# The last norm, the binarised weights, the up and the down product of a two-layer graph network as one stage

### Which function is being tuned?

```python
def _layernorm(x, axis=-1, eps=1e-05):
    m = jnp.mean(x, axis=axis, keepdims=True)
    v = jnp.var(x, axis=axis, keepdims=True)
    return (x - m) / jnp.sqrt(v + eps)

def _L1_ffn_ref(x, w1, b1, w2, b2):
    def _binarize(w):
        alpha = jax.lax.stop_gradient(jnp.mean(jnp.abs(w), axis=1, keepdims=True))
        bw = alpha * jnp.sign(w)
        return w + jax.lax.stop_gradient(bw - w)
    bw1 = _binarize(w1)
    h = jnp.einsum('bsd,hd->bsh', x, bw1) + b1
    h = jax.nn.gelu(h, approximate=False)
    bw2 = _binarize(w2)
    out = jnp.einsum('bsh,dh->bsd', h, bw2) + b2
    return out
...
x = x + _L1_gnn_ref(...) + _L1_mix_ref(xn[None], L1_mix_W_qkv, L1_mix_W_proj, L1_mix_b_proj)[0]
x = x + _L1_ffn_ref(_layernorm(x, axis=-1)[None], L1_ffn_w1, L1_ffn_b1, L1_ffn_w2, L1_ffn_b2)[0]
return x
```

### What was edited?

`phase_norm("n3")`, `phase_binarize`, `phase_up("u1")` and `phase_down("d1")` become one block, `phase_last`. `phase_out` adds its bias to the residual ahead of each chunk's products, and for "o1" it takes the norm's statistics (`bn_stats`) tile by tile after the second and the fourth chunk. In `phase_last` the 12 weight pieces are loaded, reduced to the sum of magnitudes (VectorE), replaced by their signs (ScalarE), turned and evacuated (ScalarE) between the token tiles of the norm. The activations are split into a high part (ScalarE, at the evacuation) and a low part (VectorE). Up and down are each two float32r products per block, high and low part against the signs. The magnitude of w1 is the scale of the Gelu activation; that of w2 is a row, spread over partitions by a store to and a load from device memory (`AL`), and multiplied in at the evacuation of the down product, in an operation ahead of the addition. Up runs by thirds of the tokens (418, 416, 416 columns), with the down product of the first three tiles between the second and last third. The bias of the down product is added to the residual ahead of its products, and the output is stored by token tile.

```diff
--- before.py
+++ after.py
@@ -156,6 +156,7 @@
         KS, VS = scratch("KS", (N, D)), scratch("VS", (N, D))
         DR = scratch("DR", (NQ, QE), F16)
         YS = scratch("YS", (NS * TS, D))
+        AL = scratch("AL", (8, 128))
         ptile = lambda ap: ap.rearrange("(t p) n -> p t n", p=P)
@@ -1230,7 +1231,9 @@
                                                     stage2[:, (u % 3) * 512:(u % 3) * 512 + wd],
                                                     ALU.mult).then_inc(s_ce, 1)
-        def phase_out(name, sides, nk, bias, residual):
+        half_stats = small[0:P, 0:12 * NT].rearrange("p (t n) -> p t n", t=NT)
+        def phase_out(name, sides, nk, bias, residual, stats=False):
@@ -1297,8 +1300,19 @@
                             nc.vector.tensor_tensor(lo[:, :, at], x[:, :, at], hi[:, :, at].bitcast(F32),
                                                     ALU.subtract).then_inc(s_xl, 1)
                     dve.wait_ge(s_b, 16)
+                    def stats_of(c, t):
+                        nc.vector.bn_stats(half_stats[:, t, (c // 2) * 6:(c // 2) * 6 + 6],
+                                           tokC[:, t, (c // 2) * 512:(c // 2) * 512 + 512])
                     for c in range(NC):
                         dve.wait_ge(s_r[c], 32)
+                        chunk = tokC[:, :, c * CW:(c + 1) * CW]
+                        nc.vector.tensor_tensor(chunk, chunk, brow[:, c * CW:(c + 1) * CW]
+                                                .rearrange("p (o n) -> p o n", o=1).to_broadcast([P, NT, CW]), ALU.add
+                                                ).then_inc(s_ch, 1)
+                        dve.wait_ge(s_ch, c + 1)
                         for t in range(NT):
                             part = tokC[:, t, c * CW:(c + 1) * CW]
                             dve.wait_ge(s_mm, c * NT + t + 1)
@@ -1308,10 +1322,12 @@
                                                     ).then_inc(s_free, 1)
                             if t == NT // 2 and c < NC - 1:
                                 rest_of_w(c + 1)
-                        chunk = tokC[:, :, c * CW:(c + 1) * CW]
-                        dve.wait_ge(s_free, 4 + (c + 1) * NT)
-                        nc.vector.tensor_tensor(chunk, chunk, brow[:, c * CW:(c + 1) * CW]
-                                                .rearrange("p (o n) -> p o n", o=1).to_broadcast([P, NT, CW]), ALU.add)
+                            if stats and c % 2 and t:
+                                dve.wait_ge(s_free, 4 + c * NT + t)
+                                stats_of(c, t - 1)
+                        if stats and c % 2:
+                            dve.wait_ge(s_free, 4 + (c + 1) * NT)
+                            stats_of(c, NT - 1)
         def phase_up(name, weights, bias_at):
@@ -2532,74 +2548,232 @@
                             rl[:, 16 * i:16 * i + 16].rearrange("p (w o) -> p w o", o=1).to_broadcast([128, 16, GD]),
                             ALU.mult).then_inc(s_o, 1)
...
+        def phase_last():
+            (s_own, s_var, s_sd, s_y, s_tr, s_hi, s_lo, s_ld, s_ab, s_sg, s_wt, s_we, s_al, s_row, s_up, s_ge, s_hh, s_hl,
+             s_mm, s_ev, s_ok, s_st) = (sem("f1_" + x) for x in (
+                 "own", "var", "sd", "y", "turned", "xhi", "xlo", "alpha_col", "abs", "sign", "wturned", "wevac", "alpha",
+                 "rows", "up", "gelu", "hhi", "hlo", "down", "downevac", "tile", "stored"))
+            s_w = [sem(f"f1_w{i}") for i in range(4)]
+            moments = small[0:P, 120:120 + 2 * NT].rearrange("p (t n) -> p t n", n=2)
+            sd = small[0:P, 140:140 + NT]
+            a1, a2 = small[:, 152:156], small[:, 160:168]
+            y = stage2[0:P, 0:2 * D].rearrange("p (i n) -> p i n", i=2)
+            slot = [stage1[:, 0:D], stage1[:, D:2 * D], bigC[:, NT * D:NT * D + D], bigC[:, NT * D + D:NT * D + 2 * D]]
+            s1 = [x[:, i * D:(i + 1) * D].rearrange("p (k n) -> p k n", k=KD)
+                  for x in (stage_r[2], stage_r[3]) for i in range(2)]
+            s2 = (ring_r[:, :].rearrange("p i k n -> p (i k n)")[:, 0:4 * D].rearrange("p (k n) -> p k n", k=4))
+            arow, brow = more[0:P, 0:D], more[0:P, D:2 * D]
+            x_hi = bigB_r[:, 0:KD * N].rearrange("p (k n) -> p k n", k=KD)
+            pieces = [(A["L1_ffn_w1"], j, D) for j in range(4)] + [(A["L1_ffn_w2"], j, 512) for j in range(8)]
+            beside = [[t] for t in range(8)] + [[8, 9], [10, 11]]
+            blocks_of = lambda q: pieces[q][2] // 512
+            turned_by = lambda q: sum(blocks_of(p) for p in range(q))
+            wbank = lambda q, b: bank[4 + (turned_by(q) + b) % 4]
+            ready = [0] * 3 + [1] * 3 + [2] * 4
+            half = lambda h: slice(512 * h, 512 * h + 512)
             with nc.Block() as block:
                 @block.sync
                 def _(sp):
...
+                    for q, (src, j, n) in enumerate(pieces):
+                        if q >= 4:
+                            sp.wait_ge(s_wt, turned_by(q - 3))
+                        sp.dma_start(slot[q % 4][:, 0:n], src[j * 128:(j + 1) * 128, :]).then_inc(s_w[q % 4], 16)
+                        if q == 3:
+                            in_parts(sp, brow, row_bc(A["L1_ffn_b2"], D), s_row)
+                    sp.wait_ge(s_al, 2)
+                    sp.dma_start(AL.rearrange("j p -> p j"), a2, allow_slow_non_contiguous=True).then_inc(s_ld, 16)
+                    sp.wait_ge(s_ld, 16)
+                    in_parts(sp, arow, row_bc(AL.rearrange("j p -> (j p)"), D), s_ld)
+                    for t in range(NT):
+                        sp.wait_ge(s_ok, t + 1)
+                        in_parts(sp, out[t * P:(t + 1) * P, :], tokC[:, t, :], s_st)
+                    sp.wait_ge(s_st, 32 * NT)
+                @block.tensor
+                def _(pe):
+                    def weights_turned(q):
+                        pe.wait_ge(s_sg, q + 1)
+                        for b in range(blocks_of(q)):
+                            if turned_by(q) + b >= 4:
+                                pe.wait_ge(s_we, turned_by(q) + b - 3)
+                            for k in range(4):
+                                m = nc.tensor.transpose(wbank(q, b)[:, k * 128:(k + 1) * 128],
+                                                        slot[q % 4][:, (4 * b + k) * 128:(4 * b + k + 1) * 128], ident[:, :])
+                            m.then_inc(s_wt, 1)
+                    def up(ch):
+                        a, wd = RCH[ch]
+                        for m in range(4):
+                            to = bank[(0 if ch else 4) + m][:, 0:wd]
+                            for k in range(KD):
+                                for i, x in enumerate((x_hi, featA_r)):
+                                    last = nc.tensor.matmul(to, s1[m][:, k, :], x[:, k, a:a + wd],
+                                                            start=(k + i == 0), stop=(k == KD - 1 and i == 1))
+                            last.then_inc(s_up, 1)
+                    def down(t):
+                        pe.wait_ge(s_hl, 4 * (ready[t] + 1))
+                        at = slice(t * P, (t + 1) * P)
+                        for h in range(2):
+                            u = 2 * t + h
+                            if u >= 4:
+                                pe.wait_ge(s_ev, u - 3)
+                            for m in range(4):
+                                for i, x in enumerate((x_hi, featA_r)):
+                                    last = nc.tensor.matmul(bank[4 + u % 4][0:P, :], x[:, m, at], s2[:, m, half(h)],
+                                                            start=(m + i == 0), stop=(m == 3 and i == 1))
+                            last.then_inc(s_mm, 1)
+                    for t in range(NT):
+                        pe.wait_ge(s_y, t + 1)
+                        if t >= 2:
+                            pe.wait_ge(s_lo, 2 * t - 2)
+                        for h in range(2):
+                            for k in range(4):
+                                m = nc.tensor.transpose(bank[2 * (t % 2) + h][:, k * P:(k + 1) * P],
+                                                        y[:, t % 2, (4 * h + k) * 128:(4 * h + k + 1) * 128], ident[0:P, 0:P])
+                            m.then_inc(s_tr, 1)
+                        for q in beside[t]:
+                            weights_turned(q)
+                    pe.wait_ge(s_we, turned_by(len(pieces)))
+                    pe.wait_ge(s_lo, 8)
+                    up(0)
+                    pe.wait_ge(s_lo, 2 * NT)
+                    up(1)
+                    pe.wait_ge(s_ge, 4)
+                    for t in range(3):
+                        down(t)
+                    pe.wait_ge(s_ge, 8)
+                    up(2)
+                    for t in range(3, NT):
+                        down(t)
                 @block.scalar
                 def _(act):
...
+                    def signs(q):
+                        act.wait_ge(s_ab, q + 1)
```

(105 more changed lines are left out.)

### What does the profiler show before the change?

One profiled execution on the slowest core, in us unless ns is written; L12 is line 12 of the kernel. 1 busy time (PEld: TensorE's weight loads), 2 busy tenths in 40 slices (PEclk: granted clock), 3 DMA queues, 4 the chain that ended last, 5 costly groups with the idle time before them and its releaser, 6 DMA issues. The chain is left out here.

```text
span 3711.2 us, 52243 instructions
## 1 busy us (share of the span) xinstructions
PE 2926.9 (79%) x15844; PEld 2393.8 (65%) x15845; DVE 1849.2 (50%) x3192; ACT 790.0 (21%) x1430; POOL 489.0 (13%) x470
## 2 busy tenths in 40 slices
PE   2999899699998777069994638978888888679577
PEld 2865478588987645056662537867768777659545
DVE  4079941255445434832223447766566666352433
ACT  1110111222321021011221123333333333130111
POOL 0000000000000000000112034544344343000000
PEclk9999999899998879558997669999999999889778
DMA  4000012111114101134754243333233233541001
GB/s 145 27 23 0 1 40 57 37 37 38 35 48 139 45 12 56 57 128 160 280 199 129 77 91 99 95 83 91 76 81 88 72 87 82 146 95 35 23 23 61
DMA packets 208996, 287.30 MB, mean 77 GB/s; under 512 B 45158, under 2 KB 168787, under 8 KB 207769
## 3 DMA queue, kind: packets, MB, share of 16 engines
q1 hardware_dynamic: 149430, 194.42, 17.9%
q0 software_dynamic: 54320, 71.87, 7.2%
q10 hardware_dynamic: 5040, 18.35, 1.2%
HBM read 218.33 MB, written 64.60 MB: 76 GB/s over the span
## 5 line engine op out<-in xcount | busy, mean ns | idle before, releaser
L2151 POOL DMA_INDIRECT bigB<-XL,edge_ix x320 | 406.1, 1269 | 146.2 <-issue 73.1
L567 PE MATMUL banks<-ident,stage 125*128 125x125 f32 x400 | 85.0, 386 | 318.9 <-DVEq L529 310.2
L2191 PE MATMUL banks<-bigB,bigC 125*128 x960 | 264.5, 422 | 49.6 <-ACT bigC L2285 47.9
L577 PE MATMUL banks<-stage_r,featA_r 128*125 128x256 f32 x960 | 271.8, 283 | 21.4 <-DVE bigB_r L1297 13.1
L567 PEld LDWEIGHTS banks<-ident,stage 125*128 125x128 f32 x400 | 68.8, 203 | 335.3 <-issue 300.6
L1690 POOL DMA_INDIRECT featA<-XN,tok_i x35 | 33.0, 944 | 1904.5 <-POOLq L1473 1659.6
L577 PE MATMUL banks<-stage_r,bigB_r 128*125 128x256 f32 x960 | 272.1, 283 | 0.0
L2191 PEld LDWEIGHTS banks<-bigB,bigC 125*128 125x128 f32 x960 | 192.2, 205 | 101.1 <-issue 66.7
L577 PE MATMUL banks<-ring_r,featA_r 128*125 128x256 f32 (+1 forms) x800 | 246.0, 307 | 0.0
L740 PE MATMUL banks<-stage 125*125 125x500 f16 (+1 forms) x1068 | 221.8, 361 | 4.7 <-DVE stage L697 4.7
L577 PEld LDWEIGHTS banks<-stage_r,featA_r 128*125 128x125 f32 x960 | 180.6, 188 | 22.7 <-issue 22.7
(11 more groups left out here) (399 smaller groups left out, 6403.2 us busy)
## 6 DMA issues: line engine op xcount, KB each, us to landing
bigC<-in_L_ffn_W SPq DMA_DIRECT2D x32, 1024.0 KB, 10.5
YS<-featA ACTq DMA_DIRECT2D x35, 512.0 KB, 4.3
bigC<-DR SPq DMA_DIRECT2D x80, 125.0 KB, 3.1
XN<-stage SPq DMA_DIRECT2D x20, 448.0 KB
ring<-in_L_mix_W_qkv SPq DMA_DIRECT2D x8, 1024.0 KB, 7.9
bigB<-XL,edge_ix POOLq DMA_INDIRECT x320, 4.0
KS<-bigC SPq DMA_DIRECT2D x20, 250.0 KB
VS<-bigC SPq DMA_DIRECT2D x20, 250.0 KB
```

The costliest lines, as they stand in the source:

```text
L567: m = nc.tensor.transpose(bank[2 * i + k // 4][:, (k % 4) * P:(k % 4 + 1) * P], y[:, i, k * 128:(k + 1) * 128], ident[0:P, 0:P])
L577: m = nc.tensor.matmul(out_, a, b, start=(i == 0), stop=(i == len(todo) - 1))
L2151: nc.gpsimd.indirect_dma_start(out=xg[:, (k * 4 + g) * XW:(k * 4 + g + 1) * XW], out_offset=None, in_=XL, in_offset=bass.IndirectOffsetOnA ...
L2191: m = nc.tensor.matmul(sq(banks[:, ds((i + 2) % 3 + 5, 1), 0:XW]), pts[:, g, :], xg[:, ds(at * 4 * XW + g * XW, XW)], start=(g == 0), stop ...
```

### What were the times without the change?

| | us |
|---|---|
| median of 3 runs | 3712.2 (3708.32 to 3713.29) |
| the profiled execution's own time | 3712.91 |
| its span in the trace | 3711.2 |
| TensorE matmul busy | 2926.9 (79%), 15844 instructions |
| VectorE busy | 1849.2 (50%) |
| ScalarE busy | 790.0 (21%) |
| mean granted TensorE clock | 0.885 of full speed |

### What did the forecast say?

Stage borders and one engine at a time were taken to set the time. Up starting near 3517, products ending near 3598 and a tail of about 6 us gave a span near 3604, time 3605 us, range 3588 to 3625.

### Did it help?

Change in run time: -3.4%.

The changed kernel took 3584.82 us (median of 4 runs, 3580.81 to 3586.52) beside 3712.27 us for the kernel before: a ratio of 0.966, 95% interval 0.9647 to 0.9672, 127.5 us less. The forecast was 3605 us, 3588 to 3625.

A forecast was written before the change was run, and what follows sets the result against it.

The forecast's parts named there:

- The start of the first tile: Head of the last stage: bias addition and statistics leave the path; first weight piece holds the first normalised tile, about 3477.
- The ten tiles with the weights between them: Norm tiles interleaved with weight pieces: 3 to 4 us each on VectorE and ScalarE; up starts near 3517, 44 us earlier.
- The products: Up 192 products, 38 us; down 160, 38.5 us; 5 us for waits and lower clock; end near 3598, against 3694.
- The tail: End of the kernel: one tile's eviction and store, about 6 us, against 17 before.
- The magnitude row's way through device memory: Last stage: the row's round trip hides behind the first two thirds of up, adding no time.
- The case against the change: Last stage: magnitude row over 100 us, or tiles waiting in turn for four engines; about 3720 us; chance of slower 0.01.

### Why the forecast had the direction but not the size

The change replaces the last norm, the making of binary weights, and the up and down products, four stages, by one. It took the kernel from 3712.27 to 3584.82 us. The forecast said 3605. It had the three places of the gain (head, products, tail) and the direction; it put the stretch from the projection's last eviction to the end at 135.5 us, and the trace has 115.6. Every term was forecast too long, so the error of no term hid that of another. Term by term:

- **The start of the first tile: nearly right.** Forecast 8.5 us after the projection's last eviction, measured 6.7. The forecast said that the first weight piece would hold it, and it did: VectorE waited 2.36 us for that load. The 6 us that the forecast gave the piece to arrive were read wrongly, though: they were VectorE's idle time (5.87 us) in the kernel before, where the load took 3.6 us from its issue (3508.82 to 3512.39). In the changed kernel it took 3.5 (3465.33 to 3468.80).
- **The ten tiles with the weights between them: the step that failed.** Forecast 3 to 4 us a tile and 40 us in all, measured 28.4 (3470.18 to 3498.60). The mechanism was right, the size off. The forecast built its price on 0.8 us for normalising, 1.2 for the sum of a weight piece and two subtractions, for which it named no figure, and then took 4 us, the upper end of its own range, for every tile. The trace has 0.72, 1.13 and 1.17 us (both subtractions) back to back on VectorE, 3.02 us, with no wait in the loop: ten tiles at that are 30.2 us, so 9.8 of the 11.6 us too much are the step from 3 to 4 us, for which the forecast gave no row. In the other 1.8 us two things offset each other: VectorE's part was 24.8 us and not 30.2, since 8 of the 12 pieces have half the columns (0.60 us to sum, 2.49 us a tile) and the subtractions of two tiles are not on the path, and 3.6 us of ScalarE follow its last sum. With the sums taken twice (9.2 us more work on VectorE) this part of the kernel grew by 9.4 us, so the sum of VectorE's instructions was the estimate to use. This term alone is 11.6 of the 19.9 us missed.
- **The products: right in kind, 5.5 us too long.** Forecast 81 us with 5 for waits and a low clock, measured 75.5. There was no wait. The slow clock cost 1.9 us: 192 up products at the 0.190 us of the last third are 36.5 us (the forecast had 0.197 and 38), and up took 38.3. Down took 0.233 us each where the forecast had 0.241; that figure was an average over a stretch that itself began at half the clock (granted 0.50 from 3636.3 to 3640.2 us of the kernel before).
- **The tail: nearly right.** Forecast 6 us, measured 5.0, against 17.0 before, when the last half of the columns got a bias pass of 5.5 us and then one store of 2500 KB in two parts. The changed kernel stores by token tile, and only the last tile's 500 KB are open at the end. No run undid this alone; the two traces show it.
- **The magnitude row's way through device memory: off the path, as forecast.** (It is the row of w2's magnitudes.) The load that brings the row back came free 9.6 us after the store of its 1024 separate 4-byte elements had been issued. It was issued at 3507.57 and moved its data until about 3511.5; VectorE's first subtraction of the hidden layer, which needs it, began at 3515.40 and had waited for ScalarE. So about 4 us were to spare. The case against the change, a row that takes over 100 us or tiles that wait in turn for four engines, did not come about.

**The main cause.** The gain of 127.5 us has three parts: the products (57.5 us), the head ahead of them (57.6) and the tail (12.0). The stretch from the first up product to the last eviction of down went from 133.0 to 75.5 us, and 49.4 of these 57.5 us are passes of TensorE: with up as one plain float32 product per block and down as three float32r products again (the low part left out of up, the high part taken twice in down), the changed kernel's products took 49.4 us more, and the kernel 3632.47 us. Of the other 8 us, 5.0 are the splitting of the hidden layer and the weights, which stood between up and down in the chain before. The signs have no low part, so two products of a high and a low activation are enough; the Trainium skill, page "FP8 and Floating Point Precision", section "TensorE Precision Notes", counts four passes for true float32, and the runs come near it: 0.698 us for a float32 product of 416 columns (22.35/32), 0.190 us for a float32r one (12.15/64), a factor of 3.7.

The head, from the last eviction of the projection to the first up product, went from 92.7 to 35.1 us. Put back one at a time on the changed kernel, VectorE's two passes that multiply magnitudes into the weights cost 19.4 us, weights after the tiles instead of between them 10.8 us, and statistics inside the stage instead of between the projection's evictions 8.8 us. Such single prices need not add up exactly. If they are added, 18.6 us are left; of these 2.8 are the bias pass, which the trace shows moved ahead of the last evictions. The rest was not taken apart: in the trace before, the statistics' loop took 19 us where 20 statistics back to back take 12.0, the weights' evictions lay on VectorE (16 banks, 10.7 us busy), and VectorE stood idle for 5.9 us ahead of the first weight piece. No run put the evictions back. That these make up the remainder is argued, not shown. The third part is the tail, 12.0 us, where the output is now stored tile by tile.

That the trace of the changed kernel is 132.1 us shorter and not 127.5 is no effect of the change: 4.9 us lie ahead of the projection, in code that is the same, and that point moves by as much between executions.

### What carries over to other kernels?

When several engines work in turns on one stage, add up each engine's own instructions per turn, with every shape at its own price, and take the largest sum; allow for hand-offs only where something in the order of the work forces one, as behind the last turn (3.6 us here). Then look how close the next engine comes: here it was 2 us in 35. A weight that is signs times a magnitude per row is exact in a reduced format once the magnitude is moved to the eviction, which drops a whole set of products and the passes that made the weights. Work that hides in an engine's idle time between evictions (statistics, bias) is worth at most its back-to-back duration, not the time that its stage took before, and less where a wait would have hidden a part: 8.8 us here for 18 statistics that take 10.7 back to back, where the old stretch of 20 took 19.

### What did the runs show of the hardware that was not expected?

- A store of 4 KB to device memory in 1024 separate 4-byte elements took 9.6 us from issue to the release of the next transfer, where a 512 KB load of whole rows took 3.6 us in the kernel before (3508.82 to 3512.39).
- ScalarE was within about 2 us of VectorE over a head of 35 us: 9.3 us of added signs lengthened the head by 7.1 us, 9.2 us of added sums on VectorE by 9.4.
- After 2.20 us without a product, behind a stretch at full clock in which TensorE had been busy for 11.16 of 17.30 us, the first 3.7 us of products ran at a granted clock of 0.54. That cost 1.9 us.
- After 7.7 us without work, eight transposes of 125 columns took 1.93 us at a granted clock of 0.50; two tiles later, at full clock, eight took 1.02 us.
